# Attention in a fused block: row maxima sent in two halves of the heads, and the causal mask of the transposed scores carried by 48 constant rows

**Profiler page.** The page is one execution under the profiler, slowest core; times in us unless marked ns, Lnnn a source line. Parts: engine busy times, 40 slices in busy tenths (PEclk is TensorE's granted clock), DMA queues, the critical chain, the costliest instruction groups (busy, mean ns, idle before and its releaser), DMA issues.

```text
span 474.9 us, 12583 instructions
## 1 busy us (share of the span) xinstructions
PE 398.1 (84%) x3510; PEld 287.8 (61%) x3518; DVE 417.4 (88%) x1132; ACT 318.4 (67%) x861; POOL 261.4 (55%) x494
## 2 busy tenths in 40 slices
PE   1769888988977999899889988889998768888886
PEld 0336566756764677676667666666554456656665
DVE  4999999999889989989888988888757999999994
ACT  4677888887634777777767777766762466666743
POOL 6565666564425767767667776655750443333331
PEclk9998999999999999999999999999799999999999
DMA  7887000002554554455444455540000000000001
GB/s 218 242 132 134 5 0 0 2 0 82 141 138 127 150 150 130 126 150 145 125 122 130 131 134 149 129 126 4 3 1 2 1 24 12 22 22 22 22 16 40
DMA packets 38441, 39.32 MB, mean 83 GB/s; under 512 B 1789, under 2 KB 35453, under 8 KB 36093
## 3 DMA queue, kind: packets, MB, share of 16 engines
q1 hardware_dynamic: 38397, 38.79, 31.3%
HBM read 21.91 MB, written 10.49 MB: 68 GB/s over the span
## 4 chain that ended last, share of the span: by engine, by line
PE 29%; issue 24%; DVE 19%; ACT 11%; DMA 10%; POOL 5%; ACTq 1%; POOLq 0%; DVEq 0%; SPq 0%
DMA q_stack<-nmT 10%; PE bank L1349 5%; PE bank L1376 5%; ACT probs L811 4%; PE bank L1316 3%; PE bank L1293 2%; PE bank L1380 2%; PE bank L1203 2%; DVE f_h L1042 2%; ACT hq_magic L688 2%; POOL hq_out L564 2%; DVE hq_normed L899 2%; PE bank L1154 2%; PE bank L1406 2%; PE bank L1204 2%
## 5 line engine op out<-in xcount | busy, mean ns | idle before, releaser
L1086 DVE TENSOR_REDUCE nm<-bank 128x2 f32<-128x512 f32 (+1 forms) x192 | 126.6, 682 | 21.2 <-PE bank L1316 18.7
L811 ACT ACTIVATE probs<-bank 128x512 f32<-128x512 f32 x192 | 109.4, 607 | 41.7 <-PE bank L1349 40.9
L640 POOL TENSOR_SCALAR_AFFINE_SELECT probs<-probs 128x256 f32<-128x256 f32 (+1 forms) x192 | 90.5, 485 | 62.3 <-ACT probs L811 59.9
L1349 PE MATMUL bank<-q_stack,k_stack 75*128 75x256 bf16 (+1 forms) x512 | 74.6, 250 | 16.3 <-DMA q_stack<-nmT 9.6
L1316 PE MATMUL bank<-k_stack,q_stack 127*128 127x256 bf16 (+1 forms) x512 | 73.2, 246 | 1.5 <-DVE nm L1086 1.5
L1349 PEld LDWEIGHTS bank<-q_stack,k_stack 75*128 75x128 bf16 x512 | 37.6, 98 | 35.8 <-ACT probs L811 14.7
L1203 PE MATMUL bank<-wguT,f_xT 128*128 128x352 f32 x128 | 52.4, 492 | 6.2 <-ACT f_xT L734 4.0
L1234 PE MATMUL bank<-wdT,f_hT 128*128 128x128 f32 (+1 forms) x384 | 53.4, 275 | 1.4 <-ACT f_hT L752 1.4
L1234 PEld LDWEIGHTS bank<-wdT,f_hT 128*128 128x128 f32 (+1 forms) x384 | 49.9, 192 | 6.5 <-issue 0.9
L741 ACT ACTIVATE f_silu<-bank 128x352 f32<-128x352 f32 x64 | 29.2, 456 | 30.6 <-PE bank L1204 30.4
L1204 PE MATMUL bank<-wguT,f_xT 128*128 128x352 f32 x128 | 48.7, 463 | 0.0
(11 more groups left out here) (152 smaller groups left out, 925.4 us busy)
## 6 DMA issues: line engine op xcount, KB each, us to landing
q_stack<-q_parts SPq DMA_DIRECT2D x16, 576.0 KB
k_stack<-k_parts SPq DMA_DIRECT2D x16, 576.0 KB
q_parts<-qk_parts SPq DMA_DIRECT2D x16, 192.0 KB, 2.1
k_parts<-qk_parts SPq DMA_DIRECT2D x16, 192.0 KB, 2.4
v_stack<-zeros_bf SPq DMA_DIRECT2D x1, 2048.0 KB, 10.5
k_parts<-qk_parts SPq DMA_DIRECT2D x16, 128.0 KB, 2.3
out_dram<-x_all SPq DMA_DIRECT2D x15, 128.0 KB, 1.8
q_stack<-mask_q SPq DMA_DIRECT2D x1, 1664.0 KB
```

The costliest lines, as they stand in the source:

```text
L640: nc.gpsimd.affine_select(out=v, in_=v, compare_op=ALU.is_ge, fill=0.0, base=0, pattern=[[0, heads], [1, P]], channel_multiplier=-1).then_ ...
L811: nc.scalar.activation(probs[:, c, :], ps[:, :], ACT.Exp, scale=SCALE).then_inc(done, 1)
L1086: nc.vector.tensor_reduce(nm[:, j, h0:h0 + n], ps[:, :].rearrange("p (h k) -> p h k", h=n), AX_X, ALU.max, negate=True).then_inc(done, 1)
L1349: last = nc.tensor.matmul(ps[:, w * n:w * n + w], k_stack[0:SROWS, s, HG * g + h, k0:k0 + P], q_stack[0:SROWS, s, HG * g + h, q0:T], start ...
```

**Timings so far.**

| what | value |
|---|---|
| time, median of 3 runs | 478.81 us (476.38 to 479.56) |
| span of the profiled execution | 474.9 us |
| busy in the span: TensorE (PE), VectorE (DVE), ScalarE (ACT), GpSimd (POOL) | 398.1, 417.4, 318.4, 261.4 us |
| busy from 160 to 260 us, attention alone: PE, DVE, ACT, POOL | 92.03, 88.79, 74.00, 69.99 us |
| the group of row maxima on VectorE | x192, 126.6 us |
| the group of masks on GpSimd | x192, 90.5 us |
| matmuls of the scores and of the transposed scores | x512 each, 73.2 and 74.6 us |

**Computes.**

```python
def _L0_attn_ref(X, Wq, Wk, Wv, Wo, bo):      # b, t, c = 16, 256, 128; H = 16; D = 8
    Q = (X @ Wq).reshape(b, t, H, D).transpose(0, 2, 1, 3)   # K, V alike
    A = jnp.einsum('bhqd,bhkd->bhqk', Q, K) / SCALE
    causal = jnp.tril(jnp.ones((t, t), dtype=bool))
    A = jnp.where(causal[None, None], A, -jnp.inf)
    A = jax.nn.softmax(A, axis=-1)
    Y = jnp.einsum('bhqk,bhkd->bhqd', A, V)
    return Y.transpose(0, 2, 1, 3).reshape(b, t, c) @ Wo + bo

x = x + 0.5 * _L0_ffn_ref(_layernorm(x), w_gate, w_up, w_down)
x = x + _L0_attn_ref(_layernorm(x), Wq, Wk, Wv, Wo, bo)
x = x + 0.5 * _L0_ffn_ref(_layernorm(x), w_gate, w_up, w_down)
```

**Change tried.** The row maxima are taken in an order in which the first six steps cover heads 0 to 7 and the last six heads 8 to 15. Each half has its own split (`ns0`, `ns1`), transpose, copy and DMA (`nm0`, `nm1`): `nm0` stands behind `S9` of the same batch, `nm1` in the next turn where `nm` stood, and `ST0` waits for the first half and `ST6` for the second. The maxima are split into two parts instead of three, with one subtraction: the upper half of the words of the f32 maximum is read as its first bf16 part. The constant mask rows, 48 instead of 52, now serve one block of 128 by 128, and the diagonal blocks of both the scores and the transposed scores use them; the matmuls are cut to blocks of 128 columns, those off the diagonal without the mask rows. GpSimd's masks are gone, and the values' matmuls wait for the exponentials.

```diff
+HALVES = 2
+HH = H // HALVES
+S_BLOCKS = [block for g in range(GROUPS) for block in ((0, HG * g, HG), (1, HG * g, 2), (1, HG * g + 2, 2))]
-SROWS = QROWS + PARTS
-MASK_RUN = 5
-MASK_ROWS = -(-T // MASK_RUN)
+NM_PARTS = 2
+SROWS = QROWS + NM_PARTS
+MASK_RUN = 3
+MASK_ROWS = -(-P // (16 * MASK_RUN)) * 16
...
-    "S0 S1 S2 S3 S4 S5 S6 S7 S8 S9 S10 S11",
-    "nmS nm ST0 ST1 ST2 ST3 ST4",
+    "S0 S1 S2 S3 S4 S5 S6 S7 S8 S9 S10 S11 ns0 nm0",
+    "ns1 nm1 ST0 ST1 ST2 ST3 ST4",
...
-nmS ST5 S0 oT0 third  ST6 n0 S1  ST7 nm lnN S2 stack  ST8 S3 oT1 n1 AV0 AV1 bias
-ST9 oc0 xT S4  ST10 xTc lnS S5 yT  yTc ST11 lnA S6  ST0 lnE S7 wo qk c1
-ST1 wa S8  ST2 split S9 AV2 AV3  ST3 c2 oc1 sS S10 v  ST4 sA S11 sE
+ns1 ST5 S0 oT0 third  ST6 n0 S1  ST7 nm1 lnN S2 stack  ST8 S3 oT1 n1 AV0 AV1 bias
+ST9 oc0 xT S4  ST10 xTc lnS S5 yT  yTc ns0 ST11 lnA S6  ST0 lnE S7 wo qk c1
+ST1 wa S8  ST2 split S9 nm0 AV2 AV3  ST3 c2 oc1 sS S10 v  ST4 sA S11 sE
...
-            def load_nm(b, s, it):
-                wait_apart(sp, taken["nm"], b + 1, passed_sp)
-                if not first(b, NM_TURNS):
-                    wait_apart(sp, filled["ST"], CHUNKS * (b - NM_TURNS + 1), passed_sp)
-                sp.dma_start(q_stack[QROWS:SROWS, s, :, :], nmT[:, s, :]).then_inc(nm_loaded, 16)
+            def load_nm(half):
+                heads = slice(HH * half, HH * half + HH)
+
+                def f(b, s, it):
+                    wait_apart(sp, taken["nm"], HALVES * b + half + 1, passed_sp)
+                    if not first(b, 1):
+                        wait_apart(sp, nm_loaded[half], 16 * b, passed_sp)
+                    sp.dma_start(q_stack[QROWS:SROWS, s, heads, :], nmT[:, half, s, :]).then_inc(nm_loaded[half], 16)
+                return f
...
-            def mask(c):
...
-                    wait_apart(pool, taken["ST"], CHUNKS * b + c + 1, passed_pool)
-                    v = probs[:, c, :].rearrange("p (h q) -> p h q", q=stride)[:, :, 0:P]
-                    nc.gpsimd.affine_select(out=v, in_=v, compare_op=ALU.is_ge, fill=0.0, base=0,
-                                            pattern=[[0, heads], [1, P]], channel_multiplier=-1).then_inc(masked, 1)
...
-            pool_steps.update({f"ST{c}": mask(c) for c in range(CHUNKS)})
...
-            def split_max(b, s, it):
...
-                nc.vector.tensor_copy(nm_parts[:, :, 0, :], nm[:, :, :]).then_inc(nm_step, 1)
...
-                nc.vector.tensor_tensor(nm_rest[:, :, :], nm[:, :, :], nm_parts[:, :, 0, :], ALU.subtract).then_inc(nm_step, 1)
...
-                nc.vector.tensor_copy(nm_parts[:, :, 1, :], nm_rest[:, :, :]).then_inc(nm_step, 1)
...
-                nc.vector.tensor_tensor(nm_parts[:, :, 2, :], nm_rest[:, :, :], nm_parts[:, :, 1, :], ALU.subtract).then_inc(nm_step, 1)
+            def split_max(half):
+                def f(b, s, it):
+
+                    dve.wait_ge(taken["S"], CHUNKS * b + CHUNKS // HALVES * (half + 1))
+                    upper = nm_upper(s, half)
+                    nc.vector.tensor_tensor(upper[:, :, HH:], nm[:, s % NM_BUFFERS, half, :, 0:HH], upper[:, :, 0:HH], ALU.subtract).then_inc(nm_step, 1)
+                return f
...
             def scores(c):
...
-                    for h in range(n):
-                        last = nc.tensor.matmul(ps[:, keys * h:keys * h + keys], q_stack[0:ROWS, s, h0 + h, P * j:P * j + P],
-                                                k_stack[0:ROWS, s, h0 + h, 0:keys], start=True, stop=True)
+                    for h in range(n):
+                        for i in range(j + 1):
+                            rows = ROWS if i == j else QROWS
+                            last = nc.tensor.matmul(ps[:, keys * h + P * i:keys * h + P * i + P], q_stack[0:rows, s, h0 + h, P * j:P * j + P],
+                                                    k_stack[0:rows, s, h0 + h, P * i:P * i + P], start=True, stop=True)
...
             def scores_T(c):
...
-                    if c == 0:
-                        pe.wait_ge(nm_loaded, 16 * (b + 1))
-                    heads, k0, q0 = (range(2 * r, 2 * r + 2), 0, 0) if r < 2 else (range(HG), P, P)
-                    w = T - q0
-                    for n, h in enumerate(heads):
-                        last = nc.tensor.matmul(ps[:, w * n:w * n + w], k_stack[0:SROWS, s, HG * g + h, k0:k0 + P],
-                                                q_stack[0:SROWS, s, HG * g + h, q0:T], start=True, stop=True)
+                    if c % (CHUNKS // HALVES) == 0:
+                        pe.wait_ge(nm_loaded[c // (CHUNKS // HALVES)], 16 * (b + 1))
+                    heads, i = (range(2 * r, 2 * r + 2), 0) if r < 2 else (range(HG), 1)
+                    blocks = [(h, j) for h in heads for j in range(i, NT)]
+                    for n, (h, j) in enumerate(blocks):
+                        rows = ROWS if i == j else SROWS
+                        last = nc.tensor.matmul(ps[:, P * n:P * n + P], k_stack[0:rows, s, HG * g + h, P * i:P * i + P],
+                                                q_stack[0:rows, s, HG * g + h, P * j:P * j + P], start=True, stop=True)
...
             def attend(g):
...
-                    pe.wait_ge(masked, CHUNKS * b + 3 * g + 3)
+                    pe.wait_ge(taken["ST"], CHUNKS * b + 3 * g + 3)
```

More of the change, by code:

```diff
@@ L23 @@
 CHUNKS = 3 * GROUPS
+HALVES = 2
+HH = H // HALVES
+S_BLOCKS = [block for g in range(GROUPS) for block in ((0, HG * g, HG), (1, HG * g, 2), (1, HG * g + 2, 2))]
 PARTS = 3
 QROWS = PARTS * PARTS * D
-SROWS = QROWS + PARTS
-MASK_RUN = 5
-MASK_ROWS = -(-T // MASK_RUN)
-MASK_POWER = 25
+NM_PARTS = 2
+SROWS = QROWS + NM_PARTS
+MASK_RUN = 3
+MASK_ROWS = -(-P // (16 * MASK_RUN)) * 16
+MASK_POWER, MASK_KEPT, MASK_SPLIT = 50, 26, 25
 ROWS = SROWS + MASK_ROWS
@@ L97 @@
 NM_TURNS = ATT_UNROLL - 1
+NM_BUFFERS = 2
+FIRST_SCORES_AT = 4
 FFN1_END = 13
@@ L112 @@
 REST_TRANSPOSES = "f.hT0 f.hT1 f.dn0 f.dn1"
-REST_SCORES = "S0 S1 S2 lnS S3 f.hT0 S4 lnA S5 f.hT1 S6 lnE S7 f.dn0 S8 f.dn1 S9 S10 S11"
+REST_SCORES = "S0 S1 S2 lnS S3 f.hT0 S4 lnA S5 f.hT1 S6 lnE S7 f.dn0 S8 ns0 f.dn1 S9 S10 nm0 S11"
 FULL = " ".join(ATT_ORDER)
@@ L117 @@
               (None, 3, "bias"), (None, 4, "bias"), (None, 5, FULL), (None, 6, FULL), (None, 7, FULL)]
-LAST_PROBS = "nmS ST5 oT0 n0  ST6 nm f.xq  ST7 oT1  ST8  ST9 n1  ST10  ST11 AV0 yT f.xr"
+LAST_PROBS = "ns1 ST5 oT0 n0  ST6 nm1 f.xq  ST7 oT1  ST8  ST9 n1  ST10  ST11 AV0 yT f.xr"
 LAST_RESIDUAL = "f.lnN f.xa  ST0  ST1 AV1 oc0 yTc  ST2 AV2  ST3  ST4 AV3 wo f.xq oc1 wa sS sA sE"
@@ L136 @@
 assert sorted(FFN_ORDER) == sorted(FFN_LAG) and sorted(FFN2_ORDER) == sorted(FFN2_LAG) and sorted(ATT_ORDER) == sorted(ATT_LAG)
-ATT_BANK = {"oT0": "at0", "oT1": "at0", "yT": "at0", "wo": "at0", "nm": "at1", "xT": "at1", "qk": "at1", "v": "at1"}
+ATT_BANK = {"oT0": "at0", "oT1": "at0", "yT": "at0", "wo": "at0", "nm0": "at1", "nm1": "at1", "xT": "at1", "qk": "at1", "v": "at1"}
 ATT_BANK.update({f"S{c}": f"s{c % 3}" for c in range(CHUNKS)})
@@ L142 @@
 AV_BANK = "ot0"
-SERIES = {k: (k, 0, 1) for k in ("xT", "qk", "v", "nm", "yT", "wo")}
+SERIES = {k: (k, 0, 1) for k in ("xT", "qk", "v", "yT", "wo")}
+SERIES.update({f"nm{n}": ("nm", n, HALVES) for n in range(HALVES)})
 SERIES.update({f"oT{j}": ("oT", j, NT) for j in range(NT)})
@@ L169, in bank_user_before, with place @@
     for back in range(it + 1):
-        for s in (earlier if back == 0 else users[::-1]):
-            if 0 <= it - back - ATT_LAG[s] < batches:
+        for s in sorted(users, key=lambda s: -place(s, it - back)):
+            if (back or place(s, it) < place(step, it)) and 0 <= it - back - ATT_LAG[s] < batches:
                 return s, it - back - ATT_LAG[s]
     return None
+def place(step, it):
+    return len(ATT_ORDER) if step == "nm0" and it == FIRST_SCORES_AT else ATT_ORDER.index(step)
 def first(b, n):
@@ L308, in macaron_kernel @@
         zeros_bf = sb("zeros_bf", [P, HG, P], BF16)
-        mask_q, mask_k = sb("mask_q", [MASK_ROWS, T], BF16), sb("mask_k", [MASK_ROWS, T], BF16)
-        ones = sb("ones", [PARTS, T], BF16)
+        mask_q, mask_k = sb("mask_q", [MASK_ROWS, NT, P], BF16), sb("mask_k", [MASK_ROWS, NT, P], BF16)
+        ones = sb("ones", [NM_PARTS, T], BF16)
         half_power = sb("half_power", [P, NT])
@@ L376, in macaron_kernel @@
         v_stack = sb("v_stack", [P, ATT_UNROLL, NT, H * VW])
[L377 to L380, removed]
+        nm = sb("nm", [P, NM_BUFFERS, HALVES, NT, NM_PARTS * HH])
+        nmT = sb("nmT", [NM_PARTS * HH, HALVES, ATT_UNROLL, T], BF16)
         row_inv = sb("row_inv", [P, NT, H])
@@ L383, in macaron_kernel, with nm_upper @@
         yT = sb("yT", [P, T])
+        def nm_upper(s, half):
+            return nm[:, s % NM_BUFFERS, half].bitcast(BF16).rearrange("p j (w two) -> p j w two", two=2)[:, :, :, 1]
         def v_slots(s, n):
@@ L435, in macaron_kernel @@
         parts_stored, stacks_loaded, bias_added = sem("parts_stored"), sem("stacks_loaded"), sem("bias_added")
```

(107 more changed lines are left out.)

**Forecast.** In-order VectorE (11.3 us a batch) and TensorE (11.7 plus 0.15 us), sharing three banks, reach neither floor: 12.15 us, 1.05 us less. Ten batches' 10.5 us plus 2 us: 478.8 - 12.5 = 466.3, predicted 466 us, 459 to 474 us.

**After the run.** The edit cost 1.3% of the run time.

| what | before | after |
|---|---|---|
| time, median of 4 runs each | 477.6 us (474.52 to 479.56) | 483.5 us (482.09 to 484.81) |
| span of the profiled execution | 474.9 us | 482.8 us |
| busy PE, DVE, ACT, POOL | 398.1, 417.4, 318.4, 261.4 us | 405.8, 404.4, 322.2, 171.3 us |

The ratio is 1.0128, with a 95% interval of 1.0087 to 1.017: the change makes the kernel 1.3% slower. VectorE and GpSimd have less to do, as forecast, and the time still rose.

A forecast was written before the change was run, and what follows sets the result against it.

The forecast's parts named there:

- The wait for the transfer goes: TensorE, before a batch's first transposed scores: with each half of the maxima sent well ahead, the 1.16 us wait goes.
- its two waits: TensorE, per batch: 1.16 us before the first transposed scores and 0.34 us more behind an exponential.
- VectorE's split gets shorter: VectorE, splitting the row maxima: four operations taking 0.86 us become two, about 0.4 us.
- The narrow matmuls are nearly free: TensorE, scores: 64 added 128-column matmuls per batch cost almost nothing; four take 0.25 us against 0.24 us for two wide.
- The rival given beside the forecast: Narrower matmuls cost 0.03 us more apiece, 1.9 us per batch, ending near 487 us; slower by over 1% got 0.06.
- The size of a turn: Attention stage, one batch: about 12.15 us instead of about 13.2 us, 1.05 us less.
- The first batch and the tail give 2 us: Outside the ten batches counted: the first batch and the tail without masks give another 2 us.

**Why the prediction was wrong.**

**The main cause.** The change is slower because the transposes of the first half of the maxima were put, in TensorE's order, four short steps behind the q/k projection and into the same bank of PSUM, the memory that takes TensorE's results. VectorE frees that bank only when it comes to `qk_rest`, its last read of the projection, about 1.2 us after TensorE arrives at the transposes. TensorE stood still there 12 times, 14.4 us in all, and the values' matmuls and the next scores stood behind it. In nine turns of the attention pipeline (one batch each, from the seventh q/k projection to the sixteenth), VectorE then idled 22.8 us for want of scores, where it had idled 9.5 us. With the transposes in another bank and nothing else changed, the kernel took 472.64 us instead of 483.5 us, 1.7% below the kernel before (ratio 0.9829, 0.9728 to 0.993); with them 1.3 us of work later in the same bank it took 472.03 us.

On TensorE the sum of a turn comes out: 1.21 us of new wait for the bank and 0.44 us more busy time, less 0.80 us of wait for the transfer of the maxima and 0.13 us for exponentials, is 0.72 us, and a turn went from 13.22 to 13.93 us.

**The bank rule.** The Trainium skill, "PSUM — Partial Sum Buffer", section "PSUM bank collisions raise a hardware error", wants PSUM guarded by bank and quadrant, not by address. The kernel guards by whole banks, and the trace shows what that costs here: transposes that share no data with `qk_rest` wait 1.19 us for it in one of the turns. No run here shows a collision. The Trainium skill, "Perfetto Trace Analysis", section "Optimizing Tensor Performance", has independent groups of matmuls rotate through banks, so that the emptying of one runs beside the next; the run with the other bank agrees, with no wait left for `qk_rest` at the transposes in the nine turns and 10.9 us less in the median time.

**"The wait for the transfer goes": right, and the step that failed is beside it.** TensorE waited 7.2 us for the transfer in nine turns before the change and not at all after. But the prediction's sum for TensorE, 11.7 us a turn without its two waits plus 0.15 us for the new transposes, has no term for a wait at those transposes. It put that wait at nothing without a reason, and it measured 1.21 us a turn. The position of the new transposes and of their bank's readers both stood in the diff and in the code, and the order of VectorE's rows around `qk_rest` could be read from the trace of before.

**"VectorE's split gets shorter": right, and worth nothing.** The forecast was 0.4 us a turn. The rows of the split fell from 7.6 to 3.2 us in nine turns, 0.49 us a turn. VectorE's work as a whole fell by more, from 105.9 to 98.9 us, 0.78 us a turn. The rest is nearly all one small instruction, `aln_var_eps`, whose mean went from 456 to 157 ns. It goes to 160 ns as well when GpSimd's masks alone are left out of the kernel before, so this part is the masks', which the prediction did not count for VectorE. All of it became idle time, since VectorE was waiting for TensorE.

**"The narrow matmuls are nearly free": right.** With matmuls as wide as before, the changed kernel took 482.64 us against 483.5 us, waited the same 10.9 us for the bank, and kept TensorE busy 0.08 us less in a turn. The rival given beside the forecast, 0.03 us more for each of 64 matmuls or 1.9 us a batch, named the right direction for the wrong reason.

**The size of a turn was too small in any case.** The forecast was 12.15 us. With the wait away, a turn took 12.85 us (other bank) and 12.67 us (later place). TensorE was busy 12.36 us of the first (111.24 us in nine turns), against 11.98 us before (107.84 us); the forecast had put its work at 11.85 us. It took 13.2 us less the two waits of one turn, 1.50 us, where in the mean of nine turns they came to 1.23 us, and one of them, for the exponentials, did not go (0.43 to 0.30 us a turn). The new transposes take 0.20 to 0.24 us from start to start, not 0.15 us. So with TensorE busy for 96% of a turn little is left to gain there, and the prediction's 466 us was too low even for the change that it had in mind: about 6 us by the medians (472 us), 2 to 3 us by the ratios (0.9829 and 0.9801).

**"The first batch and the tail give 2 us": half right.** Behind the nine turns the change gained 3.3 us; the kernel before without its masks gained 2.5 us there (177.1 against 179.6 us), in one profile each, so most of that gain goes with the masks, as forecast. Ahead of the nine turns the change lost 4.7 us. Two of the 12 waits for the bank lie there, 2.6 us. But the kernels with the other bank and the later place, where none or 0.5 us of these two waits is left, came to the seventh projection as late: all four other kernels with the change did, by 4 to 5.5 us (180.28 to 181.83 us against 176.33 us). In each of these five profiles TensorE ran at half its clock for some microseconds between 130 and 164 us, which the profile of the kernel before does not show. Why is not settled. The kernel before without its masks also had such a stretch and came only 1.3 us late, and leaving out the matmuls on zeros that keep TensorE at work there gained nothing (483.51 us), so what the change itself adds ahead of the nine turns stays open.

**What to carry to other kernels.**

When a step is moved forward in an in-order engine, list what it waits for besides its data: the last reader of the buffer that it writes, and when that reader's own order lets it run. A wait of 1.2 us in front of the work that feeds a second engine costs both, and it can turn a sound change into a slower one; one other bank, or one other place in the order, turned 1.3% slower into 1.7% or 2.0% faster. Time an engine spends off the path (here 90 us of masks) buys nearly nothing when it is taken away.

**What the runs showed of the hardware.**

At the start of attention, TensorE's granted clock fell to half behind stretches with idle time. In the change without its matmuls on zeros, TensorE was busy 2.19 us of the 4 us from 148 us on, and the next 4 us ran at a granted clock of 0.50, the lower of its two levels. With them it was busy 3.79 us of the same 4 us, and the clock stayed at 1.00 in both. In the time of the kernel this came out even: 483.51 against 483.5 us. These matmuls did not keep it up in every kernel: with the first half's transposes in another bank they are all there, but TensorE idled 1.79 us for a transfer of the maxima until 153.55 us and then ran at 0.50 from 154 to 158 us. Ahead of them, the change as made was busy 1.54 us of the 4 us from 130 us on and ran at 0.50 from 134 to 137 us.

A small instruction of VectorE on 128x2 elements, `aln_var_eps`, took 456 ns in the mean of nine turns in the kernel before, whose GpSimd works on its masks, and 160 ns with those masks left out.
